# An attention and mixture-of-experts layer on one core: three fp32r passes for every key tile, routing work moved to GpSimd, projection ahead of the transposes, a shorter prologue, four input buffers

## What was changed

All eight key tiles go through three fp32r passes, so `x_hi`, `x_lo`, `pT` and `pT_lo` cover all key tiles, and `low_turned` subtracts 1024 columns for each tile in place of 512. TensorE, ScalarE and VectorE take the projection's part of a step ahead of that tile's transposes. GpSimd computes the logits (two operations for each chunk), the token numbers and the integer places; VectorE does without these and normalises the two gates with fewer operations. GpSimd's order within a chunk changes. The warm-up is 8 and 3 matmuls in place of 10 and 6. The inputs rotate through four buffers, and batches 4 to 7 are loaded when a buffer comes free. Cut to its core:

```diff
@@ -122,7 +123,7 @@
             xT_lo = [sb1(f"xT_lo{i}", [P, S], F32R) for i in range(2)]
-            x_tok = [sb1(f"x_tok{i}", [P, TILES, D]) for i in range(NB)]
+            x_tok = [sb1(f"x_tok{i}", [P, TILES, D]) for i in range(INPUTS)] * (NB // INPUTS)
             w_rows = [sb1(f"w_rows{i}", [P, D]) for i in range(4)]
@@ -163,16 +163,13 @@
             summed = sb1("summed", [P, CHUNK, DE])
-            logits = sb1("logits", [P, CHUNK, E])
-
-            top = sb1("top", [P, CHUNK, 8])
+            logits = sb1("logits", [P, CHUNK, E + 8])
+
             top_i = sb1("top_i", [P, CHUNK, 8], U32)
-            top_f = sb1("top_f", [P, CHUNK, 2])
             picked_h = sb1("picked_h", [P, CHUNK + 1, 2, E], BF16)
...
             gate_sum = sb1("gate_sum", [P, 4, CHUNK])
-            gate_p = sb1("gate_p", [P, CHUNK, 2])
             rank = sb1("rank", [P, CHUNK, 2, E])
@@ -307,7 +305,7 @@
             sp.dma_start(bias_rows[E:2 * E, :], b_2).then_inc(biases_in, 16)
-            for n in range(2, NB):
+            for n in range(2, INPUTS):
@@ -318,6 +316,13 @@
                 sp.dma_start(bias_parts[i:i + 1, :, :], bias_split[:, i, :]).then_inc(expert_in, 16)
+
+            for n in range(INPUTS, NB):
+
+                sp.wait_ge(proj_filled, PROJECTIONS * (n - INPUTS) + 2)
+                sp.wait_ge(x_lo_ready, n - INPUTS + 1)
+                sp.wait_ge(res_ready, 4 * (n - INPUTS) + 4)
+                sp.dma_start(x_tok[n][:], x_v[n]).then_inc(x_in[n], 16)
@@ -393,10 +398,20 @@
                 c = C % 2
-                pool.wait_ge(var_ready, C + 1)
+                pool.wait_ge(var_ready, 2 * C + 1)
                 pool.tensor_tensor(rstd[:, c, :], var[:, c, :], minus_half[:], ALU.pow).then_inc(rstd_ready, 1)
                 pool.wait_ge(rstd_ready, 2 * C + 1)
+                pool.wait_ge(var_ready, 2 * C + 2)
                 pool.tensor_tensor(shift[:, c, :], minus_mean[:, c, :], rstd[:, c, :], ALU.mult).then_inc(rstd_ready, 1)
+
+                wait(pool, mask_ready, C)
+                pool.tensor_tensor(logits[:, :, 0:E], summed[:, :, D:DE],
+                                   rstd[:, c, :].rearrange("p (t a) -> p t a", a=1).to_broadcast([P, CHUNK, E]),
+                                   ALU.mult).then_inc(logits_ready, 1)
+                pool.wait_ge(logits_ready, 2 * C + 1)
+                pool.tensor_tensor(logits[:, :, 0:E], logits[:, :, 0:E],
+                                   br_bc[:].rearrange("p (a e) -> p a e", a=1).to_broadcast([P, CHUNK, E]),
+                                   ALU.add).then_inc(logits_ready, 1)
@@ -414,11 +429,27 @@
                 pool.wait_ge(x_hi_ready, n + 1)
-                pool.tensor_tensor(x_lo[n % 2][:], x_tok[n][:, KH:KT, :], x_hi[n % 2][:].bitcast(F32),
+                pool.tensor_tensor(x_lo[n % 2][:], x_tok[n][:], x_hi[n % 2][:].bitcast(F32),
                                    ALU.subtract).then_inc(x_lo_ready, 1)
+            def addresses(C):
+
+                b, n, c = rows_buffer(C), C // 2, C % 2
+                pool.wait_ge(x1_ready, C + 1)
+                pool.iota(x1[b][:, :, TOKEN:TOKEN + 1].bitcast(I32), [[1, CHUNK], [0, 1]], base=n * S + CHUNK * c,
+                          channel_multiplier=TILES).then_inc(addresses_ready, 1)
+                pool.wait_ge(place_ready, C + 1)
+                if b == c:
+
+                    for s in range(2):
+                        wait(pool, scattered[s][c], 16 * CHUNK * (C // 2))
+                pool.tensor_copy(place[b][:], place_f[:]).then_inc(addresses_ready, 1)
+                pool.tensor_copy(x1[b][:, :, PLACE:PLACE + 1].bitcast(U32), place_f[:, :, 1:2])\
+                    .then_inc(addresses_ready, 1)
+
             def scatter(C, s, tiles=range(CHUNK)):
-                pool.wait_ge(place_ready, C + 1)
+                pool.wait_ge(gates_ready, C + 1)
+                pool.wait_ge(addresses_ready, 3 * C + 3)
                 for t in tiles:
@@ -428,19 +459,23 @@
             for C in range(B):
-                scale(C)
-                residual(C + 2)
                 if C % 2 == 0:
                     low_inputs(C // 2 + 1)
+                scale(C)
                 if C:
+                    addresses(C - 1)
                     scatter(C - 1, 0)
...
                     scatter(C - 1, 1)
+                residual(C + 2)
             scatter(B - 2, 1, range(0, 1))
             scale(B)
+            addresses(B - 1)
             scatter(B - 1, 0)
             scale(A)
+            addresses(B)
             scatter(B, 0)
+            addresses(A)
             scatter(A, 0)
@@ -545,8 +580,8 @@
                 pe.wait_ge(probs_ready, s + 1)
+                wait(pe, pT_ready, s)
                 for h in range(2):
-                    wait(pe, pT_ready[h], s)
                     for t in range(4):
@@ -556,20 +591,14 @@
                 if r == 0:
-                    for h in range(2):
-                        pe.wait_ge(pT_ready[h], CHUNK * (C + 1))
+                    pe.wait_ge(pT_ready, CHUNK * (C + 1))
                     pe.wait_ge(x_lo_ready, n + 1)
...
                 for k in (2 * r, 2 * r + 1):
-                    h, i = k // KH, k % KH
-                    ends = dict(start=(k == 0), stop=(k == KT - 1))
-                    if h:
-                        mm = three_passes(value_sum[:], x_hi[n % 2][:, i, :], x_lo[n % 2][:, i, :],
-                                          pT[c][h][:, i, :], pT_lo[c][:, i, :], **ends)
-                    else:
-                        mm = pe.matmul(value_sum[:], x_tok[n][:, k, :], pT[c][h][:, i, :], **ends)
+                    mm = three_passes(value_sum[:], x_hi[n % 2][:, k, :], x_lo[n % 2][:, k, :],
+                                      pT[c][:, k, :], pT_lo[c][:, k, :], start=(k == 0), stop=(k == KT - 1))
                 if r == 3:
@@ -614,7 +643,7 @@
                 r = j % CHUNK
-                if r == 3:
+                if r == 3 or C < 2:
                     return
@@ -636,9 +665,9 @@
                         score(s + 1)
-                    turn(s)
                     if projecting:
                         project_step(n + 1, j, C)
+                    turn(s)
                     if C >= 1:
@@ -647,10 +676,10 @@
             pe.wait_ge(warm_ready, 1)
-            for _ in range(10):
+            for _ in range(8):
                 pe.matmul(scores[1][:, 0, :], warm_rows[:, 0:P], warm_rows[:], start=True, stop=True)
             products_setup(0)
-            for _ in range(6):
+            for _ in range(3):
                 pe.matmul(scores[1][:, 0, :], warm_rows[:, 0:P], warm_rows[:], start=True, stop=True)
@@ -766,7 +795,7 @@
                 wait(act, values_ready, 2 * (n - 2) + 2)
-                act.copy(x_hi[n % 2][:], x_tok[n][:, KH:KT, :]).then_inc(x_hi_ready, 1)
+                act.copy(x_hi[n % 2][:], x_tok[n][:]).then_inc(x_hi_ready, 1)
@@ -783,8 +812,8 @@
                     act.wait_ge(turned_ready, 2 * s + h + 1)
-                    act.copy(pT[c][h][:, :, r * P:(r + 1) * P], turned[:, h, :].rearrange("p (k q) -> p k q", k=KH))\
-                        .then_inc(pT_hi_ready if h else pT_ready[0], 1)
+                    act.copy(pT[c][:, h * KH:(h + 1) * KH, r * P:(r + 1) * P],
+                             turned[:, h, :].rearrange("p (k q) -> p k q", k=KH)).then_inc(pT_hi_ready, 1)
@@ -818,9 +847,9 @@
                     s = TILES * n + j
-                    take_turned(s)
                     if projecting and j in PROJECTION_AT:
                         project(n + 1, PROJECTION_AT[j])
+                    take_turned(s)
                     if s + 1 < NB * TILES:
@@ -977,11 +1006,11 @@
                     wait(dve, values_ready, C - 1)
-                dve.wait_ge(pT_hi_ready, s + 1)
+                dve.wait_ge(pT_hi_ready, 2 * s + 2)
                 dve.tensor_tensor(pT_lo[c][:, :, r * P:(r + 1) * P],
-                                  turned[:, 1, :].rearrange("p (k q) -> p k q", k=KH),
-                                  pT[c][1][:, :, r * P:(r + 1) * P].bitcast(F32),
-                                  ALU.subtract).then_inc(pT_ready[1], 1)
+                                  turned[:].rearrange("p h (k q) -> p (h k) q", k=KH),
+                                  pT[c][:, :, r * P:(r + 1) * P].bitcast(F32),
+                                  ALU.subtract).then_inc(pT_ready, 1)
@@ -1017,46 +1047,36 @@
                 for t in range(CHUNK):
-                    then(dve.bn_aggr(mean_var[:, 0, t, :], stats[:, 0, t, :]))
+                    then(dve.bn_aggr(mean_var[:, c, t, :], stats[:, 0, t, :]))
                 sync()
-                then(dve.tensor_scalar(minus_mean[:, c, :], mean_var[:, 0, :, 0], -1.0, None, ALU.mult))
-                dve.tensor_scalar(var[:, c, :], mean_var[:, 0, :, 1], EPS, None, ALU.add)\
+                dve.tensor_scalar(var[:, c, :], mean_var[:, c, :, 1], EPS, None, ALU.add)\
                     .then_inc(var_ready, 1)
```

(108 more changed lines are left out.)

## The computation

```python
# x: (8, 1024, 128) float32; 16 experts, top 2; weights 128x128
x = layernorm(x + attention(x))      # one head of width 128, softmax over 1024 keys
x = layernorm(x + moe(x))

def attention(x):
    q, k, v = x @ w_q.T + b_q, x @ w_k.T + b_k, x @ w_v.T + b_v
    return softmax(q @ k.T / sqrt(128)) @ v @ w_out.T + b_out

def moe(x):
    probs = softmax(x @ Wr + br)
    w, i = top_k(probs, 2); w = w / max(sum(w), 1e-9)
    # per expert: gelu(layernorm(x @ W1 + b1, g1, be1)) @ W2 + b2
    return sum(w * expert_out[i])
```

## Where the time went without the edit

| what | value |
|---|---|
| time before, median of 3 runs | 605.53 us (603.91 to 605.64) |
| profiled execution, its own time | 605.89 us |
| its span | 604.1 us |
| busy in the span | PE 502.7 us (83%), PEld 389.1 (64%), DVE 457.8 (76%), ACT 360.4 (60%), POOL 337.1 (56%) |
| mean granted TensorE clock | 0.915 of full speed |

### Profiler output for the unedited kernel

One profiled execution on the slowest core, in us unless ns is written; L12 is line 12 of the kernel. 1 busy time (PEld: TensorE's weight loads), 2 busy tenths in 40 slices (PEclk: granted clock), 3 DMA queues, 4 the chain that ended last, 5 costly groups with the idle time before them and its releaser, 6 DMA issues.

```text
span 604.1 us, 12425 instructions
## 1 busy us (share of the span) xinstructions
PE 502.7 (83%) x3016; PEld 389.1 (64%) x3016; DVE 457.8 (76%) x2249; ACT 360.4 (60%) x868; POOL 337.1 (56%) x370
## 2 busy tenths in 40 slices
PE   9699999999999999999985569979888178877730
PEld 6577786777867877778763248868666166756530
DVE  4778888888888888888989448957766188888880
ACT  3567887676666675676652116757665077777730
POOL 1020236565465654665666762777777437767775
PEclk9999999999999999999998669989999678897755
DMA  6800000110001000110001564554332145455310
GB/s 173 263 9 2 1 8 30 37 33 23 24 32 38 28 22 24 37 38 22 28 32 34 131 153 116 150 151 131 100 100 61 34 115 150 137 141 149 102 42 0
DMA packets 54676, 43.83 MB, mean 73 GB/s; under 512 B 10825, under 2 KB 48409, under 8 KB 54608
## 3 DMA queue, kind: packets, MB, share of 16 engines
q1 hardware_dynamic: 44240, 25.44, 16.1%
q0 software_dynamic: 9216, 17.07, 8.7%
q10 hardware_dynamic: 1152, 0.54, 0.4%
HBM read 22.73 MB, written 22.35 MB: 75 GB/s over the span
## 4 chain that ended last, share of the span: by engine, by line
PE 51%; DVE 12%; issue 11%; SPq 9%; POOL 7%; DMA 4%; ACT 3%; ACTq 1%; POOLq 0%; DVEq 0%
PE value_sum L572 9%; PE turned L552 8%; POOL partial_rows L459 5%; PE scores L472 4%; PE scores L474 4%; PE scores L473 4%; SPq L349 4%; SPq L356 3%; DMA partial_rows<-row_out,row_in 3%; PE work L581 3%; PE scores L711 2%; POOL out_dram L459 2%; DVE raw_max L991 2%; PE value_sum L472 2%; PE value_sum L474 2%
## 5 line engine op out<-in xcount | busy, mean ns | idle before, releaser
L423 POOL DMA_INDIRECT routed_rows<-x,place x128 | 124.2, 970 | 62.2 <-issue 34.5
L459 POOL DMA_INDIRECT out_dram<-row_out,row_in x80 | 78.6, 983 | 44.7 <-issue 24.0
L459 POOL DMA_INDIRECT partial_rows<-row_out,row_in x80 | 78.6, 983 | 37.9 <-issue 21.0
L775 ACT ACTIVATE probs<-scores,minus_max 128x1024 f32<-128x1024 f32 x64 | 71.6, 1119 | 29.9 <-DVE minus_max L993 29.6
L991 DVE TENSOR_REDUCE raw_max<-scores 128x1 f32<-128x1024 f32 x64 | 78.1, 1220 | 11.9 <-PE scores L474 11.6
L786 ACT COPY pT<-turned 128x512 f32<-128x512 f32 x64 | 37.4, 584 | 69.5 <-PE turned L552 69.0
L893 ACT ACTIVATE actT<-turned,g_cols 128x128 f32<-128x128 f32 x160 | 60.2, 456 | 29.9 <-PE turned L725 28.2
L552 PE MATMUL turned<-ident,probs 128*128 128x128 f32 x512 | 66.6, 273 | 3.7 <-ACT probs L775 3.7
L552 PEld LDWEIGHTS turned<-ident,probs 128*128 128x128 f32 x512 | 59.1, 141 | 13.6 <-ACT probs L775 6.5
L397 POOL TENSOR_TENSOR rstd<-var,minus_half 128x4 f32<-128x4 f32 x16 | 16.6, 1040 | 84.9 <-DVE var L1023 84.9
L883 ACT ACTIVATE normed<-scores,row_rstd 128x128 f32<-128x128 f32 x160 | 45.4, 371 | 30.7 <-DVE row_rstd L1292 30.7
(11 more groups left out here) (231 smaller groups left out, 1170.8 us busy)
## 6 DMA issues: line engine op xcount, KB each, us to landing
row_in<-routed_rows SPq DMA_DIRECT2D x160, 66.0 KB
partial_in<-partial_rows SPq DMA_DIRECT2D x80, 64.0 KB
x_tok<-in_L_attn_x_dram SPq DMA_DIRECT2D x8, 512.0 KB, 4.4
routed_rows<-x,place POOLq DMA_INDIRECT x128, 2.3
routed_rows<-pad_row SPq DMA_DIRECT2D x24, 66.0 KB, 3.3
partial_rows<-row_out,row_in POOLq DMA_INDIRECT x80
out_dram<-row_out,row_in POOLq DMA_INDIRECT x80
partial_rows<-pad_row SPq DMA_DIRECT2D x16, 64.0 KB
```

What stands on the lines that cost most here:

```text
L423: pool.indirect_dma_start(routed[s], bass.IndirectOffsetOnAxis(ap=place[rows_buffer(C)][:, t, s:s + 1], axis=0), x1[rows_buffer(C)][:, t, ...
L459: pool.indirect_dma_start(target, bass.IndirectOffsetOnAxis(ap=index, axis=0), row_out[g % OUT_BUFFERS][:, t, :], None, bounds_check=size ...
L775: act.activation(probs[s % 2][:], scores[s % 2][:].rearrange("p a b -> p (a b)"), ACT.Exp, bias=minus_max[:, s % 2:s % 2 + 1], accum_out=t ...
```

## Expected

The prediction took TensorE to bound attention, with VectorE close behind: 605.5 us less 10.9 for the three passes, less 1.3 for the prologue, plus 2.5 for waits on VectorE gave 596 us, range 590 to 602.

## On the chip

The kernel now needs 0.59% more time.

The changed kernel takes 609.49 us (median of 11 runs, 607.15 to 611.24) against 605.93 us for the kernel before in the same comparison. The ratio is 1.0059 with a 95% interval of 1.0037 to 1.008: the change made the kernel about 0.6% slower. I had predicted 596 us. The profiled execution has a span of 607.7 us (604.1 before).

A forecast was written before the change was run, and what follows sets the result against it.

The forecast's parts named there:

- Where the change acts TensorE is the bound, so what shortens its list shortens the span.: Steady attention: TensorE busy 39.14 us of 40, VectorE 35.02, GpSimd 22.62, so less TensorE work means a shorter span.
- Three fp32r passes save 10.9 us on TensorE.: Attention's key tiles: 0.69 us in place of 0.86 for four tiles in each of 16 chunks, 10.9 us less.
- 2.5 us on steps in which TensorE waits for VectorE.: Attention steps: transposes wait for VectorE's longer pT_lo subtraction, adding 2.5 us; VectorE busy about 36 us, TensorE about 37.7.
- The prologue gives 1.3 us.: Prologue: fewer warm-up matmuls save 1.7 us at most, counted as 1.3 us since the inputs' arrival may take over.
- The projection ahead of the transposes only "gives some slack".: Attention steps: projection ahead of the transposes gives the chain through ScalarE some slack; no separate gain counted.
- The strongest way to slower, VectorE as the bound with about 613 us,: Attention: VectorE becomes the bound, some 20 of 32 us added subtraction against 12 us gained, about 613 us; chance of slower 0.07.
- GpSimd has room; the end of attention cancels.: GpSimd has room for its new work; at attention's end its hand-overs and VectorE's shorter chain about cancel.

## Review

### Why the prediction was wrong

I had predicted 596 us for the changed kernel, 9.5 us faster than before; it took 609.5 us, with a ratio of 1.0059 (1.0037 to 1.008). A batch below is eight of attention's 64 steps; in the kernel before, one takes 38.45 us.

**The main cause.** The change doubled GpSimd's subtraction that makes `x_lo`, the part of the inputs that rounding to fp32r leaves over (from 1.3 to 2.4 us), and moved it ahead of the scale in GpSimd's list. There it starts just before VectorE's small `tensor_scalar` that writes a chunk's variance, and that operation, 0.16 us before, is held for about 2.0 us until the subtraction ends. VectorE works in order, so the score maximum and the projection behind it are late, and TensorE waits 2.1 us in four chunks. Behind two of these waits, and behind one of 1.9 us in the last batch, its granted clock falls to the lower level, matmuls of 512 columns taking 0.63 us in place of 0.39. The proof is the run in which GpSimd's list stayed as it is and only the two small VectorE operations behind the statistics were written as `tensor_reduce` in place of `tensor_scalar` (without the 1e-5 that is added to the variance): the one of the variance took 0.16 us beside the running subtraction, no clock fell in attention's steady part, and the kernel took 596.15 us, 1.3% faster than the kernel before. Shrinking the subtraction to four columns gave nearly the same, 596.9 us. Swapping the subtraction behind the scale gave 600.4 us, since it then held a four-element `tensor_tensor` with two SBUF inputs for 1.2 us in place of 0.16.

The Trainium skill, "SBUF — State Buffer", section "Who interferes with whom", describes this: VectorE's second pair of SBUF ports is GpSimd's only one, an exclusive lock, and the one that issues second blocks until the first is done; it says that `tensor_scalar` can enter a 2-port mode that takes the pair, that a VectorE instruction with two SBUF inputs contends with a GpSimd instruction that reads SBUF, and that `tensor_reduce` on trn2 never contends. The traces agree on every point seen here: `tensor_scalar` held 2.03 us, `tensor_tensor` with two SBUF inputs 1.19 us, the reduce in its place 0.16 us, and the subtraction for `pT_lo`, with one input from PSUM, not at all (1.21 to 1.23 us in all 64 steps). No view shows the mode of an instruction; that `var` ran in a 2-port mode is inferred from the hold.

**"Where the change acts TensorE is the bound, so what shortens its list shortens the span."** This holds only while VectorE is on time. With GpSimd's subtraction cut to four columns, batches from the fourth on took 36.4 to 36.5 us with TensorE busy for 36.2 of them, against 38.45 before; with the hold they took 38.3 to 40.5 us.

**Three fp32r passes save 10.9 us on TensorE.** The price was right: 0.69 us for a tile against 0.86. But the term was taken as if it could be had alone. With the lower four key tiles put back as fp32 and everything else of the change kept, the kernel took 596.1 us, so the three passes did not gain 10.9 us within the change but lost about 13 us. Even with the two small operations written as `tensor_reduce` they gain nothing net, 596.15 against 596.08 us: batches from the fourth on are shorter (36.8 to 37.0 against 37.5 to 37.6 us), but the first is 0.8 us and the second 1.7 us longer (38.86 against 37.12 us). In this second batch `var` is held in no run; the passes save TensorE 1.3 us of work (35.5 us busy against 36.9), but it idles for 3.3 us in place of 0.3, 1.7 us of it for VectorE's residual sum (`summed`), and VectorE is busy for 35.3 us in place of 30.5. In the changed kernel with VectorE's subtraction halved from here on, the batch took 37.64 us in place of 38.83: VectorE's added work is most of what takes the gain back there.

**"2.5 us on steps in which TensorE waits for VectorE."** This is the term that failed. The hold alone made it about 13 us in place of 2.5: with it mostly gone, by the other form of two small operations, the changed kernel took 596.15 us in place of 609.5. I added up VectorE's busy time, found room, and took each operation's duration from the trace of before. The sum itself was sound: I had VectorE at 36 us of 40, so under 35 us in a batch of before, and it was busy for 34.4 us in a batch of 36.4 with the hold gone. What I did not ask is which operations on GpSimd would run beside which on VectorE after GpSimd's list was reordered, though the trace of before showed the effect: `rank_k`, VectorE's product of marks and ranks, took 0.78 to 0.86 us in five chunks in which it met GpSimd's subtraction and 0.28 us in most others. The doubled subtraction on VectorE makes the hold dearer: with it halved, `var` was still held for 1.7 us, but the clock did not fall, and the kernel took 599.4 us.

**The prologue gives 1.3 us.** The first maximum started only 0.43 us earlier (13.95 against 14.38 us). The forecast held on TensorE, whose first scores started 1.34 us earlier (11.39 against 12.73 us), but GpSimd's first subtraction, now 2.4 us, held the `tensor_scalar` ahead of that maximum (`shift_q`), so that it took 1.97 us, against 0.43 us before and 0.23 us where nothing runs beside it. What the sum left out is the first batch, 31.59 us against 34.29: two waits of 1.61 us for `xT_lo` that TensorE has there in the kernel before are gone. By the diff, TensorE now returns from its routing step ahead of these waits in the first two chunks; no run has this part by itself, but it stays at 31.1 us with the fp32 tiles and the order of before put back.

**The projection ahead of the transposes only "gives some slack".** This was undersized. With the lower key tiles as fp32, the kernel took 596.1 us with the projection ahead and 605.0 us with it behind. About half of these 9 us is again a hold: with the projection behind, VectorE's `minus_max` meets GpSimd's residual addition in four batches, takes 1.9 us in place of 0.22, and the batch takes 39.8 us in place of 38.4. The order by itself is worth some 0.9 us a batch (37.55 us against the 38.44 us of the one batch among the last five that has no such hold). The sum had neither this gain nor the first batch's, and it counted in full the gain of the three passes, which did not come. That my 596 us is also what the kernel takes without the hold is therefore chance.

**The strongest way to slower, VectorE as the bound with about 613 us,** named the right engine and the wrong reason: with its doubled subtraction in full and `var` no longer held, VectorE let batches of 36.8 us through from the fourth on, below the 38.45 us of before.

**GpSimd has room; the end of attention cancels.** GpSimd's load was no cost in the steady part. Behind attention its list became the path: its last scatter of the first slot starts at 346.48 us where it started at 339.70, and the first routed row comes 4.4 us later than before, of which 2.9 us is attention's own delay and about 1.5 us is this end.

### What to carry to other kernels

Before moving or lengthening an operation on GpSimd, look at which VectorE operation it will run beside: a tiny one can be held until GpSimd's ends (here a `tensor_scalar`, and operations with two SBUF inputs), and everything behind it on VectorE with it. A small operation with a duration that varies from batch to batch in the trace is the sign; writing it in a form that is not held (here a `tensor_reduce` over one element) was worth at least as much here as swapping the two jobs on GpSimd (596.2 against 600.4 us, ratios 0.987 and 0.992 with intervals that just overlap). A reordering can undo one hold and make another, so look at the durations again after each. And a wait on TensorE costs more when the clock falls behind it: batches with a wait of 2.1 us took 38.4 us without a fall and 40.5 with one, of which 1.6 us is slower matmuls.

### What the runs showed of the hardware that I had not expected

- A 128x4 `tensor_scalar` on VectorE took up to 2.44 us beside a 2.38 us `tensor_tensor` on GpSimd, and 0.17 us where nothing ran beside it; a `tensor_reduce` of the same data took 0.16 us beside it. The held `tensor_scalar` operations, in all runs, end 0.02 to 0.04 us after GpSimd's operation.
- A GpSimd `tensor_tensor` of 1024 columns with two SBUF inputs took 2.39 us, for 512 columns 1.29 us; VectorE's subtraction of 1024 columns with one input from PSUM took 1.21 to 1.23 us in all 64 steps, also beside it.
- A 128x1 `scalar_tensor_tensor` with two SBUF inputs took 1.9 us in place of 0.22, ending with a GpSimd addition of 512 columns that starts 0.6 us after it in the trace; GpSimd's scatter was running when it started.
- After an idle time of 2.11 us on TensorE matmuls of 512 columns took 0.63 us for about 3 us (clock at its lower level); after one of 2.10 us in the next batch they stayed at 0.39 us. In the run with waits of 1.8 us at most it never fell in attention's steady part.
